# A sparse graph-attention kernel: tile 0's gather split into an x half and a value half, with the adjacency loads and packs around it moved

## The edit

Tile 0's rows are gathered in two halves: the x half straight from the input x, once the indices are there; the value half from the table, with indices 2i+1 (`idx_v`, one new VectorE instruction), once the table is written. TensorE's transposes of tile 0 wait for the first, its products of tile 0 for the second. Pair 5 moves out of the ring slots into the first area, so the gathers of tiles 2 and 3 wait for three packs and not for six. Pair 5 is loaded when the x half has landed, pair 6 when the value half has landed, pair 7 after pair 5's first packing step. The packs of pairs 5, 6 and 7 move one place later: behind the scores of tiles 0, 1 and 2. Step n=1, which decodes group 1, now has pair 7's pack ahead of it.

```diff
-SPLIT = 0
+SPLIT = 1
+        idx_v = sb("idx_v", [P, SPLIT, LC], U32)
...  adj_slot and adj_earlier
-            home = [0, 1, 2, 0, 1, 2] + [q % 2 for q in range(6, PAIRS)]
+            home = [0, 1, 2] + [(q + 1) % 2 for q in range(3, PAIRS)]
...  SyncE
             sp.wait_ge(s("v_out"), 16 * HALVES)
             load_pair(4)
-            load_pair(5)
             for t in range(3):
                 own_in(t)
+
+            sp.wait_ge(s("gathx0"), 16 * LC)
+            load_pair(5)
             for t in range(3, 6):
                 masked_in(t)
-
             sp.wait_ge(s("gath0"), 16 * LC)
             load_pair(6)
             load_pair(7)
...  GpSimd
+            def gather_half(t, h):
+
+                pool.sem_inc(s("passed_p"), 1)
+                for c in range(LC):
+                    into = vals01[:, t, c, h * D:(h + 1) * D] if c < 2 else vals2[0:FILL[c], t, h * D:(h + 1) * D]
+                    index = idx_v if h else idx_all
+                    g_.indirect_dma_start(out=into, out_offset=None, in_=table_halves if h else x,
+                                          in_offset=bass.IndirectOffsetOnAxis(ap=index[0:FILL[c], t, c:c + 1], axis=0),
+                                          bounds_check=(2 * N if h else N) - 1).then_inc(s(f"gath{t}" if h else f"gathx{t}"), 16)
+
             pool.wait_ge(s("idx"), 1)
             pool.wait_ge(s("vals0"), 1)
+            gather_half(0, 0)
+            pool.wait_ge(s("idx_v"), 1)
             pool.wait_ge(s("table_x"), 64)
             pool.wait_ge(s("v_out"), 16 * HALVES)
-            gather(0)
+            gather_half(0, 1)
             gather(1)
-            pool.wait_ge(s("or1"), 6)
+            pool.wait_ge(s("or1"), 3)
...  VectorE
+                if g == 0:
+                    dve.wait_ge(s("idx"), 1)
+                    v_.tensor_scalar(idx_v[:, :, :], idx_all[:, 0:SPLIT, :], 2.0, 1.0, ALU.mult, ALU.add).then_inc(s("idx_v"), 1)
...
             pack(4)
-            pack(5)
-
-            PACKS = {-1: 6, 0: 7, 5: 8, 6: 9, 7: 10, 8: 11, 13: 12, 14: 13, 15: 14, 16: 15}
+            PACKS = {-1: 5, 0: 6, 1: 7, 5: 8, 6: 9, 7: 10, 8: 11, 13: 12, 14: 13, 15: 14, 16: 15}
...  TensorE, products
                     pe.wait_ge(s("PT"), n + 1)
+                    if n < SPLIT:
+                        pe.wait_ge(s(f"gath{n}"), 16 * LC)
...  TensorE, transposes
-                    pe.wait_ge(s(f"gath{r}"), 16 * LC * (t // RINGS) + 16 * LC)
+                    if t < SPLIT:
+                        pe.wait_ge(s(f"gathx{t}"), 16 * LC)
+                    else:
+                        pe.wait_ge(s(f"gath{r}"), 16 * LC * (t // RINGS) + 16 * LC)
```

## What the kernel has to compute

```python
x_bar = jnp.mean(x, axis=0, keepdims=True)
lQ, lK, lV = masked_x @ Wlq, x @ Wlk, x @ Wlv + blv
gQ, gK, gV = masked_x @ Wgq, x_bar @ Wgk, x_bar @ Wgv + bgv
es, eV = masked_x @ Wes, masked_x @ Wev + bev
local = jnp.where(adj, lQ @ lK.T * scale, -1e9)
glob = gQ @ gK.T * scale
m = maximum of max(local, axis=1), glob, es
le, ge, ee = exp(local - m), exp(glob - m), exp(es - m)
denom = le.sum(-1) + ge + ee
res = le / denom @ lV + ge / denom * gV + ee / denom * eV
out = layernorm(x + jnp.maximum(res, masked_x))      # x: 4096 x 256, adj: 4096 x 4096
```

## The kernel as it stood

| | before |
|---|---|
| median of 3 runs (lowest to highest) | 290.38 us (288.84 to 290.7) |
| the profiled execution: time, span | 288.7 us, 287.0 us |
| mean granted TensorE clock | 0.967 |
| busy share of the span: PE, PEld | 90%, 78% |
| busy share: DVE, ACT, POOL | 70%, 60%, 55% |
| DMA: moved, mean rate | 65.45 MB, 228 GB/s |

### Profiler output for the unedited kernel

How to read it: one execution, slowest core, us unless ns; L and a number is a source line. 1 busy time by engine, 2 the same in 40 slices (tenths; PEclk the granted TensorE clock), 3 DMA queues, 4 the chain that set the end, 5 groups by cost and what they waited for, 6 DMA issues and landing times. The chain is left out here.

```text
span 287.0 us, 5620 instructions
## 1 busy us (share of the span) xinstructions
PE 258.4 (90%) x1592; PEld 223.3 (78%) x1592; DVE 200.2 (70%) x710; ACT 171.5 (60%) x480; POOL 158.4 (55%) x207
## 2 busy tenths in 40 slices
PE   2889998927999999998999999899999999999960
PEld 2778887717888888777888888787888888888840
DVE  0464966156899776869998769889887566446675
ACT  2546543342567755675686655767775776888641
POOL 7000000076467657877776478886764787878310
PEclk9999999766999999999999999999999999999996
DMA  7999999999948954598897546975543676555111
GB/s 235 394 364 403 375 316 376 282 390 315 322 121 287 328 160 131 147 275 298 276 297 214 144 129 179 320 236 167 180 151 111 167 218 184 152 158 183 64 37 37
DMA packets 44150, 65.45 MB, mean 228 GB/s; under 512 B 8533, under 2 KB 34904, under 8 KB 44120
## 3 DMA queue, kind: packets, MB, share of 16 engines
q1 hardware_dynamic: 32840, 39.66, 42.2%
q0 software_dynamic: 6656, 20.98, 24.7%
q10 hardware_dynamic: 4624, 4.46, 4.5%
HBM read 56.69 MB, written 12.58 MB: 241 GB/s over the span
## 5 line engine op out<-in xcount | busy, mean ns | idle before, releaser
L355 POOL DMA_INDIRECT vals<-table,idx_all x96 | 108.0, 1125 | 96.0 <-issue 80.5
L939 PE MATMUL bank<-vals,PT 128*128 128x256 f32 x192 | 46.9, 380 | 0.6 <-ACT PT L480 0.6
L664 DVE CUSTOM_DVE_ANT_0 SE<-bank,bias 128x448 f32<-128x448 f32 x32 | 19.9, 622 | 35.9 <-issue 34.6
L919 PE MATMUL bank<-xTl,TT 128*128 128x320 f32 x128 | 40.3, 437 | 2.2 <-ACT xTl L521 2.2
L939 PEld LDWEIGHTS bank<-vals,PT 128*128 128x128 f32 x192 | 35.7, 190 | 5.5 <-ACT PT L480 0.8
L513 ACT ACTIVATE o_t<-y,shift,rstd 128x256 f32<-128x256 f32 x31 | 18.6, 599 | 35.0 <-POOL shift L368 32.6
L828 PE MATMUL bank<-mT,A 128*128 128x128 f32 x256 | 34.8, 280 | 0.6 <-ACT mT L412 0.6
L965 PE MATMUL bank<-wevx,mT 128*128 128x259 f32 x128 | 33.8, 387 | 0.0
L952 PE MATMUL bank<-ident,vals 128*128 128x128 f32 x192 | 26.9, 278 | 6.7 <-DMA vals<-table,idx_all 6.7
L828 PEld LDWEIGHTS bank<-mT,A 128*128 128x128 f32 x256 | 32.0, 196 | 0.8 <-ACT gKT L458 0.8
L952 PEld LDWEIGHTS bank<-ident,vals 128*128 128x128 f32 x192 | 23.3, 143 | 10.0 <-DMA vals<-table,idx_all 7.0
(11 more groups left out here) (143 smaller groups left out, 460.7 us busy)
## 6 DMA issues: line engine op xcount, KB each, us to landing
adj_area<-in_adj SPq DMA_DIRECT2D x14, 1024.0 KB, 8.1
table<-held ACTq DMA_DIRECT2D x16, 256.0 KB, 6.8
m_row<-in_L_gnn_masked_x SPq DMA_DIRECT2D x32, 128.0 KB, 4.2
table<-in_x SPq DMA_DIRECT2D x4, 1024.0 KB, 13.6
x_own<-in_x SPq DMA_DIRECT2D x32, 128.0 KB, 4.1
out_rows<-o_t SPq DMA_DIRECT2D x32, 128.0 KB, 1.8
held<-in_x SPq DMA_DIRECT2D x2, 1024.0 KB, 10.3
vals<-in_adj SPq DMA_DIRECT2D x2, 1024.0 KB, 12.5
```

The costliest lines, as they stand in the source:

```text
L355: g_.indirect_dma_start(out=into, out_offset=None, in_=table, in_offset=bass.IndirectOffsetOnAxis(ap=idx_all[0:FILL[c], t, c:c + 1], axis= ...
L664: v_.tensor_tensor_reduce(out=Et[:, 0:KEYS], in0=bank[2][:, 0:KEYS], in1=bias[t % 3][:, 0:KEYS], scale=1.0, scalar=3.0e38, op0=ALU.add, op ...
L919: last = t_.matmul(bank[2][:, P:KEYS], TT[t % 3][:, h * P:(h + 1) * P], xTl[t % 2][:, h, :], start=(h == 0), stop=(h == H - 1))
L939: last = t_.matmul(bank[4][:, 0:D], PT[n % 2][:, c + 1, :], v, start=(n >= ALONE and c == 0), stop=(c == LC - 1))
```

## A guess before measuring

It took TensorE's waits for gathered rows, then VectorE's chain to tile 1's accumulation, as the bound: 86.4 us plus 3.5 to 5 puts tile 2's products 0 to 1.6 us later, hence 290.8 us, range 287.6 to 293.4.

## Timing with the edit

The edit cost 1.7% of the run time.

The kernel became slower: 295.2 us median (293.33 to 297.39) against 290.54 us before, four runs of each, a ratio of 1.0169 with a 95% interval of 1.0117 to 1.022.

What follows compares the result with a forecast made beforehand.

Steps and rivals of the forecast that it cites:

- the landing of tile 1's rows: Tile 1's gather: last part issued at 64.53 us, median 4.5 us to landing, so rows arrive near 69.
- what follows the new wait: Tiles behind tile 2's products: they follow TensorE's pace, so the shift of 0 to 1.6 us later stays.
- The wait for tile 0's rows goes: TensorE after set-up: x half lands near 59 to 60 us, so about 6.5 of 6.74 us idle goes.
- tile 0's first transposes to escape the half clock: Tile 0's first six transposes, 1.54 us before, may escape the half clock; the next tile's six take 0.82.
- Tile 1 becomes the gate, near 69 us: TensorE, done with tile 0 near 64.5 us, waits; tile 1's transposes move from 72.39 to about 69, gaining 3.4.
- The faster way that it named: Less DMA traffic ahead of tile 1's rows lands them by 67 us: 287.4 us; faster by over 1%: 0.2.
- A return of the half clock: Ahead of tile 1's transposes: new idle of some 4.5 us may halve the clock again, costing about 1.5 us.
- VectorE takes it back at tile 1's accumulation, because pair 7's pack now stands with the decode: Pack and 3.9 us decode precede tile 1's accumulation; tile 2's products start at 90 to 91.4 us, 0 to 1.6 later.
- The chain without idle: VectorE's work by durations, without idle, would let tile 2's products start near 86.4 us; waiting adds 3.5 to 5.
- With tile 1's rows at 67 us, VectorE hardly waits and 3 us stay saved: Tile 1's rows by 67 us with the clock held give 287.4 us; faster by over 1% had chance 0.2.
- Tiles after that follow TensorE's pace, so the shift stays: Tiles behind tile 2: the shift of 0 to 1.6 us later is kept, neither growing nor shrinking.

## Looking back

### Why the kernel became slower, and where the prediction went wrong

**The main cause.** The change puts pair 7's pack (4.3 us on VectorE) into the step that already holds group 1's decode (4.2 us). From the start of tile 1's scores to the end of tile 1's accumulation VectorE then has two packs (pairs 6 and 7) and the decode to do, and needs 16.4 us (75.87 to 92.28); TensorE, which may not begin tile 2's products before that accumulation, is ready after 12.7 (88.58). It waits 3.85 us, and behind the wait it runs partly at the lower clock (mean granted clock 0.66 over 5 us), which costs 1.73 us more. Before the change the same stretch held one pack and the decode and took 11.7 us (77.59 to 89.26), and there was no wait. With the packs put back where they were the kernel took 291.68 us instead of 295.2; with the split gather taken out, pair 5 loaded early and the late packs left in, 296.36, with a wait of 4.09 us; with the decode moved out of that step, VectorE's stretch was 12.1 us and the wait was 0 (the kernel took 297.73 us all the same, from late indices further on). The step around this place, from n = 2 to n = 3, takes TensorE 6.33 us before the change; it takes 12.09 to 12.91 us in the three kernels that hold pair 7's pack and the decode in one step, and 6.33 or 6.34 in the three that don't.

**The gain was real and stayed small.** Tile 0's transposes start 4.64 us earlier, tile 1's 1.31 us. The split gather and the new storage place alone, with packs and pair 5's load as before, took 289.19 us, 0.46% below the kernel before (interval 0.11% to 0.82%). The one execution of it with a trace was a long one (292.19 us), so no trace shows where the gain sits.

**A second, smaller loss: the late load of pair 5.** With it alone put back the changed kernel took 292.9 us, and with the packs also back 289.19 instead of 291.68: some 2.4 us either way. Held back until tile 0's x half had landed, pair 5 left the DMA engines 0.62 busy from 60 to 64 us, and then moved beside tile 1's rows, which TensorE had 1.8 us later than with the early load (0.85 us of that was a later issue). With the packs back, VectorE also waited 3.91 us for the late pair itself. How much each of these gives of the 2.4 us was not separated. The Trainium skill (DMA: Bandwidth & Descriptors, Queues, rings and completion order) says that each DMA engine takes turns between the queues that have work for it. The traces agree as far as they go: of the changed kernel's gathers, those issued from 60 to 66 us, beside pairs 5 and 6, took a median of 7.7 us to land, and tile 0's value half, just ahead of them, 3.8; with pair 5 loaded early they took 7.0 and 6.2.

The prediction was 290.8 us, with 287.6 to 293.4 as its range; measured were 295.2. Its mechanism, VectorE late at tile 1's accumulation, was the right one. Two terms of its sum failed: the landing of tile 1's rows, put at 4.5 us and measured at 6.8, which made tile 2's products 1 to 2.4 us later than forecast; and what follows the new wait, put at nothing and measured at 1.73 us of lower clock and 1.1 us further on. Point by point:

- *The wait for tile 0's rows goes.* It expected them near 59 to 60 us; TensorE had them at 61.58, 6.2 us after the start of the last issue, and 2.22 us of the 6.74 stayed. It allowed for tile 0's first transposes to escape the half clock: they did (0.88 us for six), the matmuls right behind them didn't (1.93 us for four that take 1.04; the granted clock was 0.75 from 64 to 68 us).
- *Tile 1 becomes the gate, near 69 us.* Right as a mechanism, 2 us too early: it took the 4.5 us median landing over 40 to 130 us, where the gathers issued from 51 to 66 us had taken 6.4 us before the change and tile 1's now took 6.8. The faster way that it named supposed less traffic ahead of tile 1's rows; the trace shows pairs 5 and 6 moved into tile 1's gather (403 GB/s from 64 to 68 us). A return of the half clock was allowed for there and did not come (0.88 us for the six transposes behind that wait).
- *VectorE takes it back at tile 1's accumulation, because pair 7's pack now stands with the decode.* Right, and it is the main cause. The size failed: tile 2's products were put at 90 to 91.4 us and came at 92.43. VectorE idled 2.90 and 3.10 us ahead of the scores of tiles 0 and 1, 6.0 in all, where 3.5 to 5 had been allowed. The chain without idle, put at 86.4 us, was right: 86.4 and 6.0 make the 92.4 measured.
- *With tile 1's rows at 67 us, VectorE hardly waits and 3 us stay saved.* This was named as the way to a faster kernel. An earlier tile 1 does bring tile 2's products forward (to 90.66 us with pair 5 loaded early), but the wait ahead of them stays, since it comes from 16.4 us on VectorE against 12.7 on TensorE behind tile 1's scores: with these scores 1.8 us earlier the wait was 3.85 us again. And rows at 67 us could save only the 3.10 us that VectorE idled ahead of tile 1's scores, not the 2.90 ahead of tile 0's. By these rows, as an estimate, tile 2's products would start at 89.3 us, 0.4 us earlier than before the change, with the slow stretch still to come.
- *Tiles after that follow TensorE's pace, so the shift stays.* Here the larger part of the miss lies. Tile 2's products came 2.69 us later than before; the shift then grew at once by 1.73 us, since the new wait was counted only as later products and not with the lower clock behind it, and by 1.1 us in two later steps. These later losses are between 0.3 and 1.1 us in the traces of the four other kernels that decode in the same step; what sets them was not tried. The Trainium skill (TensorE: Matmul & The Clock Gate, Part 1) says that the clock has two states, 1.2 and 2.4 GHz, and that idleness brings the lower one. The trace agrees for this wait, with a mean granted clock of 1.00 before it and 0.66 in the 5 us after it; the wait of 3.46 us ahead of tile 1's transposes had no slow stretch behind it.

### What to carry to other kernels

Where two engines hand work to each other step by step, compare their work between two hand-overs, not their totals: a pack moved into a step that is already full made a wait here that an earlier start did not shrink. Price a wait of TensorE with the slow matmuls that can stand behind it, here 3.85 us and 1.73 more. And a load held back to leave room for an urgent one has to go somewhere: look at which transfer it then meets.

### What the runs showed of the hardware

- The length of a wait alone didn't tell what the clock did behind it. In the changed kernel the 2.22 us wait ahead of tile 0 was followed by slow matmuls (1.93 us for four that take 1.04), the longer one of 3.46 us ahead of tile 1 by none (1.04 us), and the one of 3.85 us by 1.73 us of loss. With the packs put back, a wait of 2.30 us was followed by slow matmuls (1.93 us for those four) and one of 2.47 us by none (1.04 us). With only pair 5's load put back, a wait of 3.85 us again cost 2.55 us behind it, not 1.73. What TensorE had done before those waits differed as well, and no run here separates the two.
- Half the bytes did not land faster where the DMA engines were busy: the x half of tile 0 (1 KB a row, from the input x) took 6.2 us to land, the whole rows (2 KB, from the table) of tile 0 before the change 6.4; the DMA share from the last issue to the landing was 0.92 and 1.05. The value half, also 1 KB a row, took 3.8 us where the share fell to 0.62, and 6.2 us with pair 5 moving beside it.
